# First stage with loads, norm copy and decay in another order; last stage with maximum rows by transposes and key stacks sent ahead of query parts

## The chip, the cores and the metric

The kernel runs on 1 core of one Trainium2 chip. The metric is the device time of one execution in microseconds (us). Engines: TensorE (PE in the profile, PEld for its weight loads), VectorE (DVE), ScalarE (ACT), GpSimd (POOL), and SyncE (SP), which here issues DMAs only.

## The reference

The input x has 4 batches of 256 tokens by 256 channels, the context 4 batches of 1601 tokens by 256. Six blocks follow, each added to x behind a layer norm:

- L0 attention (RWKV-like, 32 heads of 8 channels). Token shift mixes give r, k, v, g. Within a chunk of 128 tokens the scores `rc @ kc` are multiplied by `w_mat`, and a state carries over to the second chunk:

```
w = jnp.exp(-jnp.exp(time_decay))
pw = w.reshape(Hh, 1, 1) ** jnp.maximum(i - j - 1, 0)[None]
w_mat = jnp.where(i > j, pw, jnp.where(i == j, u.reshape(Hh, 1, 1), jnp.zeros((), x.dtype))).reshape(1, Hh, Q, Q)
att = rc @ kc * w_mat
```

- L0 cross attention, linear, 16 heads: the features relu and exp of the keys of 1601 context tokens are summed with the values once per batch.
- L0 mixture of 8 experts with top-p weights.
- L1 fast-weight attention, L1 cross attention (16 heads of 16 channels, a softmax over 1601 context tokens), and L1 feed-forward with weights from a 16-entry table.

## The kernel before

The program is a chain of three blocks, each with the instruction order of every engine written out by hand and joined by semaphores (`Signal(i, k)` is the count that says that step k of batch i is done).

**First stage** (`attention_and_context`, 0 to about 240 us). The loop runs over 5 rounds i: the front of batch i (norm, mixes, projections, scores, sums over 13 context tiles) is interleaved with the back of batch i-1 (group norm, output, linear cross attention). Before round 0, SP issues x (1 MB), the identity, 8 small tensors of the decay (`decay_list`), 10 small constants (`consts_list`), the context of batch 1 and two experts; ACT issues nine weights and the context of batch 0. `w_mat` is the tile `decay`, [128, 32 heads, 128]. GpSimd writes the exponents (L203, two halves of 16 heads), ACT takes the exponential of a half in one instruction (L327), GpSimd multiplies by `strict` (L208), DVE adds the diagonal in 16 instructions of 128x128 per half (L562). DVE's `decayed` (L476) multiplies the scores by it. A context tile p is: 4 matmuls into `ctx_bank` (L682), ACT's k_neg, v_ones and k_exp (L247, L251, L252), DVE's k_feat (L435), and sums (L694). The matmuls of tile p wait until v_ones and k_feat of tile p-1 are there, since there is one bank.

**Middle** (`experts`, about 240 to 640 us): not touched.

**Last stage** (`fast_weights_softmax_and_lut`, from about 640 us). Per batch, 16 heads go in 4 groups of 4 heads. Keys and queries are split into three bf16 parts; 6 products of parts are stacked in partitions 0 to 95 of `k_stack` and `q_stack` (`STACK` = 96, from DRAM, by DMAs of SP), and partitions 96 to 98 (`DEEP` = 99) hold ones and three bf16 parts of the negated maximum of each row. A group has 26 steps. Step t does two score matmuls (L2229) that ACT turns into probabilities (L1798, L1802); between them TensorE computes the scores of the next group once more, in the other orientation (`max_scores`, L2205, 32 units up to step 20), and DVE reduces them (`chunk_maxes`, L1970). At step 20 DVE splits the maxima in three parts (`max_parts`), at step 22 TensorE turns them (`max_rows`, L2213) and DVE copies 12 partitions x 256 to `max_row` (L1992); step 24 waits for this copy, since it writes the same bank. SP then puts the 12 rows into `q_stack` by 3 DMAs (L1593, `stack_max`), and step 0 of the next group waits for them (`max_stacked`). The steps also carry work of the batch ahead (`ahead_step_at`: norm, fast weights, queries up to step 44, keys in 8 chunks from step 46, L2137, values from step 65, L2149) and behind (`behind_step_at`). Batches 1 and 2 are a hardware loop; batch 0 has nothing behind it and batch 3 nothing ahead.

SP's order in `body`, per group g: wait for step 16 of g, first half of the key stacks of group g+2 (6 DMAs, L1570); wait for `max_row`, 3 DMAs of the maximum rows of g+1; wait for the last step of g, second half of the key stacks; after g = 0 `write_q` and `stack_q` of the next batch (L1576, L1587), which wait for the query parts of step 44; after g = 1 the 8 `write_k` (L1560).

Of the kernel before, what the change touches and what calls it, by code (L numbers as in the profile page):

```python
# [6 lines left out]
BF16 = mybir.dt.bfloat16  # L7
F32R = mybir.dt.float32r
I32 = mybir.dt.int32
ALU = mybir.AluOpType  # L10
# [3 lines left out]
P = 128  # L14
# [35 lines left out]
def attention_and_context(nc, d, x_all, ident, scratch, landing, expert_in):  # L50
# [7 lines left out]
    with ExitStack() as ctx:  # L58
# [16 lines left out]
        def q_bank(n):  # L75
# [38 lines left out]
        const_in, decay_in, x_in = sig("a_const_in"), sig("a_decay_in"), sig("x_in")  # L114
        weights_in, kv_weights_in, ctx_in = sig("a_weights_in"), sig("kv_weights_in"), [sig(f"ctx_in{n}", 16) for n in range(2)]
        zeroed, logw_ready, decay_arg, decay_exp, decay_strict, decay_ready = (sig("a_" + n) for n in (
            "zeroed", "logw_ready", "decay_arg", "decay_exp", "decay_strict", "decay_ready"))
# [26 lines left out]
        def x_of(i):  # L144
            return x_all[:, TOK * i:TOK * (i + 1), :]

        decay_list = [(logw, d["time_decay"].partition_broadcast(P)), (delta, d["delta"]), (strict, d["strict"]), (diag, d["diag"]),
                      (faaaa, d["faaaa"].partition_broadcast(P)), (logw_col, d["decay_col"]), (token_row, d["token_row"]),
                      (token_left, d["token_left"])]
        consts_list = [(maa[n], d["maa_" + n]) for n in "krvg"] + [(mask8, d["mask8"]), (blk8, d["blk8"]), (sum_mask, d["sum_mask"]), (bg_row, d["bg_row"]),  # L150
                       (gamma, d["gamma"].partition_broadcast(P)), (beta, d["beta"].partition_broadcast(P))]

        with nc.Block() as block:
            @block.sync
            def _(sp):
                sp.dma_start(x_all[:], d["x"].rearrange("b (j p) c -> p (b j) c", p=P)).then_inc(x_in.sem, 16)
# [17 lines left out]
            def _(pool):  # L174
# [24 lines left out]
                pool.wait_ge(decay_in.sem, 16 * len(decay_list))  # L199
                pool.wait_ge(logw_ready.sem, 2)  # L200
                for e in range(KT):
                    heads = slice(e * 16, (e + 1) * 16)
                    pool.tensor_tensor(decay[:, heads, :], delta[:].unsqueeze(1).to_broadcast([P, 16, P]),  # L203
                                       logw[:, heads].unsqueeze(2).to_broadcast([P, 16, P]), ALU.mult).then_inc(decay_arg.sem, 1)
                for e in range(KT):
                    heads = slice(e * 16, (e + 1) * 16)
# [14 lines left out]
            def _(act):  # L221
# [7 lines left out]
                for name in ("WoT", "XWqT", "XWgT", "XWoT"):  # L229
                    load(name)  # L230
# [2172 lines left out]
```

## Time and profile before

| | us |
|---|---|
| median of 3 runs | 1375.59 (1375.36 to 1378.21) |
| the profiled execution | 1374.81 |
| its span, first to last instruction | 1373.0 |
| PE busy | 1158.1 (84%) |
| DVE busy | 813.4 (59%) |
| ACT busy | 593.4 (43%) |
| POOL busy | 267.6 (19%) |
| mean granted TensorE clock | 0.934 of full speed |

A row of the timeline gives the start in us from the span's beginning, the duration in us, engine, line, operation, output<-inputs, sizes, the number of merged instructions, and in brackets how long the engine stood idle before it and what it waited for. Matmuls are pipelined, so a duration includes the time until the last result is out; the next matmul starts earlier.

### The profile page before, as it was taken

To read this page: it belongs to the slowest core of one execution; us is meant where nothing else is said; L and a number is where in the kernel's file an instruction comes from. 1 tells how busy PE (TensorE), PEld (TensorE's weight loads), DVE (VectorE), ACT (ScalarE), POOL (GpSimd) and SP (SyncE) were. 2 spreads that over 40 slices of the span, in tenths; PEclk is the share of its full clock that TensorE was granted. 3 is DMA by queue.
4 is the path that set the end of the run, shared out by engine and by line. 5 is a ranking of instruction groups with operands and counts; after the bars stand their busy time and mean duration, and the time that the engine had idled before them with its cause. 6 is when DMAs were issued, how large, how long until landed. Compare 5 with 4: busy or idle time off the path is not lost.

```text
span 1373.0 us, 20408 instructions
## 1 busy us (share of the span) xinstructions
PE 1158.1 (84%) x7136; PEld 748.2 (54%) x7136; DVE 813.4 (59%) x1724; ACT 593.4 (43%) x1123; POOL 267.6 (19%) x245
## 2 busy tenths in 40 slices
PE   3789898966989999996878889887998879988886
PEld 2355555544878888885424435443654436543455
DVE  2745455444567777775466846774676746766622
ACT  2232424222265555553414455544543445445530
POOL 3300000002455555533500031001300012000000
PEclk9899999995999999998878999998999989999997
DMA  9010100002111111101371043323322233233000
GB/s 316 1 49 1 48 1 1 1 0 70 47 47 47 47 47 47 39 28 64 89 138 26 24 90 73 91 37 66 90 42 78 37 66 92 41 90 52 8 9 8
DMA packets 63787, 73.71 MB, mean 54 GB/s; under 512 B 12265, under 2 KB 50346, under 8 KB 63682
## 3 DMA queue, kind: packets, MB, share of 16 engines
q1 hardware_dynamic: 60690, 66.45, 19.6%
q10 hardware_dynamic: 2992, 5.90, 1.2%
q8 instruction: 60, 0.98, 0.3%
q14 instruction: 45, 0.37, 0.1%
HBM read 59.69 MB, written 12.46 MB: 53 GB/s over the span
## 4 chain that ended last, share of the span: by engine, by line
PE 21%; issue 12%; DVE 12%; DMA 3%; SPq 2%; ACT 1%; POOL 1%; DVEq 0%; POOLq 0%; ACTq 0%
DVE chunk_max L1970 7%; PE c_bank L2243 3%; PE c_bank L2229 3%; PE c_bank L2055 3%; PE c_bank L2205 3%; PE c_bank L2137 3%; PE c_bank L2149 2%; DMA q_stack<-max_row 2%; PE c_bank L2187 1%; DVE c_den L1997 1%; PE c_bank L2160 1%; SPq L1587 1%; PE c_bank L2096 1%; SPq L1593 1%; DMA q_parts<-q_part 1%
## 5 line engine op out<-in xcount | busy, mean ns | idle before, releaser
L1798 ACT ACTIVATE probs<-c_bank 128x512 f32<-128x512 f32 x384 | 224.2, 599 | 285.3 <-PE c_bank L2229 282.5
L1970 DVE TENSOR_REDUCE chunk_max<-c_bank 128x1 f32<-128x512 f32 (+1 forms) x512 | 264.7, 568 | 134.8 <-PE c_bank L2205 133.0
L2205 PE MATMUL c_bank<-k_stack,q_stack 96*128 96x512 bf16 (+1 forms) x512 | 173.4, 367 | 27.8 <-DVE chunk_max L1970 21.8
L2229 PE MATMUL c_bank<-q_stack,k_stack 99*128 99x256 bf16 (+1 forms) x832 | 160.0, 283 | 36.6 <-DMA q_stack<-max_row 23.9
L2229 PEld LDWEIGHTS c_bank<-q_stack,k_stack 99*128 99x128 bf16 (+1 forms) x832 | 74.1, 102 | 125.3 <-issue 41.0
L2243 PE MATMUL c_bank<-probs,c_v 128*32 128x256 f32 (+1 forms) x1664 | 118.9, 401 | 3.2 <-ACT c_den L1787 1.9
L998 PE MATMUL b_bank<-lnT_hi,w_hi 128*128 128x512 f32 x256 | 104.7, 409 | 7.4 <-DVE h_full L1232 6.7
L2205 PEld LDWEIGHTS c_bank<-k_stack,q_stack 96*128 96x128 bf16 x512 | 52.0, 103 | 97.8 <-DVE chunk_max L1970 73.1
L999 PE MATMUL b_bank<-lnT_lo,w_hi 128*128 128x512 f32 x256 | 102.8, 402 | 0.0
L1000 PE MATMUL b_bank<-lnT_hi,w_lo 128*128 128x512 f32 x256 | 102.6, 401 | 0.0
L1049 POOL TENSOR_TENSOR h_lo<-h_full,h_hi 128x512 fp32r<-128x512 f32 x64 | 85.7, 1340 | 68.8 <-ACT h_hi L1096 68.8
L1227 DVE SCALAR_TENSOR_TENSOR b_g_silu<-b_g_tanh,b_bank 128x512 f32<-128x512 f32 x64 | 43.9, 685 | 71.6 <-ACT b_g_tanh L1091 71.6
L1666 POOL TENSOR_TENSOR c_var_eps<-c_mean_var,c_eps 128x2 f32<-128x2 f32 x12 | 2.3, 194 | 396.2 <-DVE c_mean_var L1846 396.1
L1096 ACT CAST h_hi<-h_full 128x512 fp32r<-128x512 f32 x64 | 39.8, 622 | 92.0 <-DVE h_full L1232 92.0
L998 PE MATMUL b_bank<-w_hi,h_hi 128*128 128x256 f32 x256 | 73.6, 287 | 4.3 <-POOL h_lo L1049 4.3
L435 DVE SCALAR_TENSOR_TENSOR k_feat<-a_ctx_bank,k_exp 128x256 f32<-128x256 f32 (+1 forms) x52 | 22.0, 423 | 90.6 <-ACT k_exp L252 89.0
L1040 POOL TENSOR_TENSOR w_lo<-landing,w_hi 128x1024 fp32r<-128x1024 f32 x24 | 57.4, 2393 | 85.8 <-ACT w_hi L1060 85.0
L247 ACT ACTIVATE k_neg<-a_ctx_bank 128x256 f32<-128x256 f32 (+1 forms) x52 | 19.9, 382 | 124.9 <-PE a_ctx_bank L682 124.9
L999 PE MATMUL b_bank<-w_lo,h_hi 128*128 128x256 f32 x256 | 73.5, 287 | 0.0
L1000 PE MATMUL b_bank<-w_hi,h_lo 128*128 128x256 f32 x256 | 73.4, 287 | 0.0
L2243 PEld LDWEIGHTS c_bank<-probs,c_v 128*32 128x32 f32 (+1 forms) x1664 | 44.0, 112 | 49.0 <-issue 21.9
L682 PE MATMUL a_ctx_bank<-a_XWkvT,lut_all 128*128 128x512 f32 (+1 forms) x104 | 54.0, 645 | 17.7 <-DVE k_feat L435 17.6
(277 smaller groups left out, 2155.3 us busy)
## 6 DMA issues: line engine op xcount, KB each, us to landing
k_stack<-k_parts SPq DMA_DIRECT2D x96, 128.0 KB, 4.3
k_parts<-k_part SPq DMA_DIRECT2D x24, 384.0 KB, 3.0
k_stack<-k_parts SPq DMA_DIRECT2D x96, 72.1 KB, 2.7
c_ctxT<-in_ctxT SPq DMA_DIRECT2D x4, 1601.0 KB, 6.8
landing<-in_gateT SPq DMA_DIRECT2D x8, 512.0 KB, 4.0
landing<-in_upT SPq DMA_DIRECT2D x8, 512.0 KB, 4.9
landing<-in_downT SPq DMA_DIRECT2D x8, 512.0 KB, 5.8
a_ctxT<-in_ctxT SPq DMA_DIRECT2D x2, 1601.0 KB, 9.6
```

The costliest lines, as they stand in the source:

```text
L682: last = pe.matmul(ctx_bank[0:m, :], ctxT[i % 2][:, k, p * P:p * P + m], w["XWkvT"][:, k, :], start=(k == 0), stop=(k == KT - 1))
L998: pe.matmul(dst, hi, moving_hi, start=first, stop=False)
L999: pe.matmul(dst, hi, moving_lo, start=False, stop=False)
L1000: return pe.matmul(dst, lo, moving_hi, start=False, stop=last)
L1040: pool.tensor_tensor(w_lo[:, e, n], w_in[:, e, n], w_hi[:, e, n].bitcast(F32), ALU.subtract).then_inc(w_lo_ready[e].sem, 1)
L1049: pool.tensor_tensor(h_lo[:, h % 2, c], h_full[:, u % 2], h_hi[:, h % 2, c].bitcast(F32), ALU.subtract).then_inc(h_lo_ready.sem, 1)
L1227: dve.scalar_tensor_tensor(g_silu[:, u % 2], g_tanh[:, u % 2], 1.0, bank[u % 2][:], ALU.add, ALU.mult).then_inc(gate_silu.sem, 1)
L1798: act.activation(probs[:, (g * PAIRS + b) % 2, t % 4].rearrange("p t s -> p (t s)"), score_bank(g, t)[:], ACT.Exp).then_inc(prob_ready.sem, 1)
L1970: dve.tensor_reduce(chunk_max[:, u % (2 * GROUP), c:c + 1], bank[MAX_BANKS[n % 3]][:, 0:width(c)], AX.X, ALU.max).then_inc(max_read.sem, 1)
L2205: pe.matmul(bank[MAX_BANKS[n % 3]][:, 0:width(c)], q_stack[0:STACK, g * GROUP + h, j * P:(j + 1) * P], k_stack[0:STACK, g % 2, h, c * CHUN ...
L2229: last = pe.matmul(score_bank(g, t)[0:m, e * SEQ:(e + 1) * SEQ], k_stack[0:DEEP, g % 2, h, tile * P:tile * P + m], q_stack[0:DEEP, g * GRO ...
L2243: last = pe.matmul(bank[6][32 * h:32 * h + 32, 0:SEQ], v_all[0:m, tile, (g * GROUP + h) * (HD + 1):(g * GROUP + h) * (HD + 1) + 32], probs ...
```

## The change

First stage. SP loads x of batch 0 alone, the identity, the 8 decay tensors in another order and 6 constants; gamma, beta, sum_mask, bg_row, the rest of x and four weights (before on ACT's queue) come after `lnT_ready(0, 1)` on the semaphore `late_in`, the context of batch 1 and the experts after the third projection. TensorE no longer waits for the constants before its first transpose; the projections of batch 0 stand ahead of context tile 0. GpSimd's decay passes are gone: ACT takes 16 exponentials of 128x128 per half with the head's exponent as scale; DVE builds a mask (diagonal times bonus, plus strict) in the tile `att` and multiplies once per half. In batch 0 the context tiles alternate between two banks.

```
-                sp.dma_start(x_all[:], d["x"].rearrange("b (j p) c -> p (b j) c", p=P)).then_inc(x_in.sem, 16)
+                sp.dma_start(x_of(0), d["x"][0].rearrange("(j p) c -> p j c", p=P)).then_inc(x_in.sem, 16)
...
+                sp.wait_ge(*lnT_ready(0, 1))
+                for t, src in late_list:
+                    sp.dma_start(t[:], src).then_inc(late_in.sem, 16)
+                sp.dma_start(x_all[:, TOK:, :], d["x"][1:].rearrange("b (j p) c -> p (b j) c", p=P)).then_inc(late_in.sem, 16)
+                for name in LATE_WEIGHTS:
+                    sp.dma_start(w[name][:], d[name].rearrange("(k p) n -> p k n", p=P)).then_inc(late_in.sem, 16)
...
+                sp.wait_ge(*proj_psum(0, 3))
                 load_ctx(1)
...
+                def decay_part(e):
+                    for h in range(e * 16, (e + 1) * 16):
+                        last = act.activation(decay[:, h, :], delta[:], ACT.Exp, scale=logw[:, h:h + 1])
+                    last.then_inc(decay_exp.sem, 1)
...
+                def decay_mask(e):
...
+                    dve.tensor_tensor(att[:, e, :, :], diag[:].unsqueeze(1).to_broadcast(each), heads, ALU.mult).then_inc(decay_bonus.sem, 1)
+                    dve.wait_ge(decay_bonus.sem, e + 1)
+                    dve.tensor_tensor(att[:, e, :, :], att[:, e, :, :], strict[:].unsqueeze(1).to_broadcast(each), ALU.add).then_inc(decay_mask_ready.sem, 1)
...
+            return chain_bank if i == 0 and p % 2 else ctx_bank
...
+                        read = n - 1 if i == 0 else n
+                        if read >= 1:
+                            pe.wait_ge(v_ones_ready.sem, read)
+                            pe.wait_ge(k_feat_ready.sem, read)
...
-                        pe.wait_ge(weights_in.sem, 16 * 8)
+                        pe.wait_ge(weights_in.sem, 16 * 4)
```

DVE's order in batch 0: mixes k, r, v, g; mask 0; `decays` (products of r and k); mask 1; context 0, context 1; `gate_silu`; scaling of gamma and beta; state; context 2; then as before. ACT's: norm copy; decay tables; projections; 16 exponentials; context 0 and 1; tanh; 16 exponentials; context 2.

Last stage. The three bf16 parts of the maxima lie beside each other per head. TensorE transposes them, [128, 3] to [3, 128], for 4 heads and 2 token tiles into partitions 96 to 98 of the score bank as bf16, and DVE copies 3 partitions x 1024 into `q_stack`. `stack_max`, `max_row` and the semaphore `max_stacked` are gone. SP's `write_q` and `stack_q(i + 1, 0)` stand in group 1, behind the first half of the key stacks, not behind group 0.

```
-                    dve.tensor_copy(max_row[:], rows_bank(g)[0:PARTS * GROUP, 0:SEQ]).then_inc(max_row_ready.sem, 1)
+                    dve.tensor_copy(q_stack[STACK:DEEP, g * GROUP:(g + 1) * GROUP, :], rows_bank(g)).then_inc(max_row_ready.sem, 1)
...
-                    for j in range(TOK):
-                        last = pe.matmul(rows_bank(g)[0:PARTS * GROUP, j * P:(j + 1) * P],
-                                         max_part[:, j].rearrange("p n h -> p (n h)"), ident_b[:], start=True, stop=True)
+                    for h in range(GROUP):
+                        for j in range(TOK):
+                            last = pe.transpose(rows_bank(g)[:, h, j * P:(j + 1) * P], max_part[:, j, h, :], ident_b[:])
...
-                        pe.wait_ge(*max_stacked(i, 48 * (g + 1)))
+                        pe.wait_ge(*max_row_ready(i, g + 1))
...
-                        if g + 1 < GROUPS or more:
-                            stack_max(*following(i, g))
+                        if more and g == 1:
+                            write_q(i + 1)
+                            stack_q(i + 1, 0)
                         if g + 2 < GROUPS or more:
                             sp.wait_ge(*score_psum(i, (g + 1) * STEPS))
                             stack_k(ni, ng, 1)
-                        if more and g == 0:
-                            write_q(i + 1)
-                            stack_q(i + 1, 0)
-                        elif more and g == 1:
+                        if more and g == 1:
                             for u in range(2 * CHUNKS):
                                 write_k(i + 1, u)
```

## Rows read from the trace of the kernel before

**Rows 1.** View of waits: who waited for whom, us in total, times, longest.

```profile
PE a_ctx_bank L682 <- DVE k_feat L435: 24.2, 16, 9.5
...
PE c_bank L2229 <- DMA q_stack<-max_row: 23.9, 8, 6.5
```

**Rows 2.** Timeline of PE: the score matmuls of a group's step 0.

```profile
722.72 0.61 PE L2229 MATMUL c_bank<-q_stack,k_stack 99*128 99x256 bf16 x2 [3.50 <-DMA q_stack<-max_row]
...
801.71 0.61 PE L2229 MATMUL c_bank<-q_stack,k_stack 99*128 99x256 bf16 x2 [6.10 <-DMA q_stack<-max_row]
...
954.38 0.61 PE L2229 MATMUL c_bank<-q_stack,k_stack 99*128 99x256 bf16 x2 [6.46 <-DMA q_stack<-max_row]
...
1124.87 0.60 PE L2229 MATMUL c_bank<-q_stack,k_stack 99*128 99x256 bf16 x2 [6.05 <-DMA q_stack<-max_row]
...
1268.67 0.39 PE L2229 MATMUL c_bank<-q_stack,k_stack 99*128 99x256 bf16 x2 [0.41 <-DMA q_stack<-max_row]
```

**Rows 3.** Timeline of SP's queue ahead of the stall at 801.71.

```profile
789.64 2.69 SPq L1587 DMA_DIRECT2D q_stack<-q_parts  x6
792.37 2.77 SPq L1570 DMA_DIRECT2D k_stack<-k_parts  x6
795.18 1.83 SPq L1593 DMA_DIRECT2D q_stack<-max_row  x3
```

**Rows 4.** Windows: length, busy PE PEld DVE ACT POOL, granted clock, DMA share, GB/s.

```profile
801.70:806.30 4.60, 4.59 (x17) 1.76 (x17) 1.91 (x3) 1.55 (x3) 0.00 (x0) 0.50 0.52 104
954.40:963.20 8.80, 8.80 (x31) 4.09 (x32) 4.41 (x7) 4.40 (x9) 2.26 (x2) 0.50 0.25 76
1124.90:1134.00 9.10, 9.10 (x32) 4.29 (x33) 4.71 (x7) 4.71 (x10) 2.26 (x2) 0.50 0.31 88
```

**Rows 5.** Timeline: the maximum rows and what stands behind them.

```profile
718.84 0.38 PE L2213 MATMUL c_bank<-ident_b,max_part 128*12 128x128 bf16 x2 [1.36 <-DVE max_part L1986]
...
790.70 0.28 PE L2213 MATMUL c_bank<-ident_b,max_part 128*12 128x128 bf16 x2
...
791.02 0.41 DVE L1992 CAST max_row<-c_bank 12x256 bf16<-12x256 f32 x1 [2.68 <-PE c_bank L2213]
...
792.95 0.60 PE L2229 MATMUL c_bank<-q_stack,k_stack 99*65 99x256 bf16 x4
```

**Rows 6.** Timeline: transposes, and DVE instructions that read PSUM.

```profile
734.89 0.60 PE L2050 MATMUL c_bank<-ident,c_lnx 128*128 128x128 f32 x4
...
643.91 1.09 PE L2050 MATMUL c_bank<-ident,c_lnx 128*128 128x128 f32 x4 [5.21 <-DVE c_lnx L1851]
...
69.41 1.23 DVE L476 TENSOR_TENSOR att<-a_quad,decay 128x1024 f32<-128x1024 f32 x1
...
1028.34 0.69 DVE L1957 SCALAR_TENSOR_TENSOR gu<-c_f_silu,c_bank 128x512 f32<-128x512 f32 x1
```

**Rows 7.** Timeline of the first stage, 0 to 70 us.

```profile
17.99 0.68 ACT L319 ACTIVATE r_decay<-token_row,logw_col 128x128 f32<-128x128 f32 x2
...
23.31 1.09 PE L646 MATMUL a_y_bank<-ident,a_lnx 128*128 128x128 f32 x4 [23.31 <-DMA beta<-in_beta]
...
31.48 2.42 ACT L260 ACTIVATE r_head<-a_quad,mask 128x512 f32<-128x512 f32 x4 [1.14 <-PE a_quad L653]
...
41.74 9.70 DVE L562 SCALAR_TENSOR_TENSOR decay<-diag,faaaa,decay 128x128 f32<-128x128 f32 x16
...
51.48 2.36 DVE L476 TENSOR_TENSOR att<-a_quad,decay 128x1024 f32<-128x1024 f32 x2
...
54.08 4.28 DVE L562 SCALAR_TENSOR_TENSOR decay<-diag,faaaa,decay 128x128 f32<-128x128 f32 x16
```

**Rows 8.** View of DMAs, 0 to 70 us: KB, us from issue to landing.

```profile
token_left<-in_token_left SPq DMA_DIRECT2D x1, 0.5 KB, 10.8
```

**Rows 9.** Timeline of PE: context tiles at the end of the first batch.

```profile
77.71 1.96 PE L682 MATMUL a_ctx_bank<-a_XWkvT,lut_all 128*128 128x512 f32 x4 [1.28 <-DVE k_feat L435]
79.50 0.63 PE L694 MATMUL a_sum_bank<-v_ones,k_feat 128*128 128x136 f32 x4
```

More of the change, by code:

```diff
@@ L198, in _ @@
                 root_of_var(0, 0)
[L199 to L206, printed above, removed]
-                    pool.wait_ge(decay_exp.sem, e + 1)
-                    pool.tensor_tensor(decay[:, heads, :], decay[:, heads, :], strict[:].unsqueeze(1).to_broadcast([P, 16, P]),
-                                       ALU.mult).then_inc(decay_strict.sem, 1)
-                pool.wait_ge(const_in.sem, 16 * len(consts_list))
                 pool.wait_ge(tables_ready.sem, 4)
@@ L339, in _ @@
                         context(i, 0)
+                    if i >= 1 and front:
                         keep_projections(i)
-                    if i == 0:
-                        decay_part(0)
                     if front:
@@ L575, in _ @@
                         mixes(i, "vg")
+                    if i == 0:
+                        dve.wait_ge(decay_in.sem, 16 * len(decay_list))
+                        decay_mask(0)
+                        dve.wait_ge(tables_ready.sem, 2)
+                        decays(i)
+                        decay_mask(1)
+                    if front:
                         context(i, 0)
@@ L581, in _ @@
                         context(j, 10)
+                    if front and i >= 1:
+                        decays(i)
                     if front:
-                        decays(i)
                         context(i, 1)
                         gate_silu(i)
+                    if i == 0:
+                        scale_gamma()
+                    if front:
                         keep_state(i)
@@ L837, in _ @@
                         context(j, 9)
+                    if i == 0:
+                        project(i)
+                        project_left(i)
+                        pe.wait_ge(kv_weights_in.sem, 16)
                     if front:
                         context(i, 0)
+                    if front and i >= 1:
                         project(i)
                         project_left(i)
+                    if front:
                         context(i, 1)
@@ L1588, in stack_q @@
                             row += HD
-                def stack_max(i, g):
-                    sp.wait_ge(*max_row_ready(i, g + 1))
-                    for n in range(PARTS):
-                        sp.dma_start(q_stack[STACK + n:STACK + n + 1, g * GROUP:(g + 1) * GROUP, :],
-                                     max_row[n * GROUP:(n + 1) * GROUP, :]).then_inc(max_stacked.sem, 16)
                 def load_ctx(i):
@@ L1618, in ahead @@
                     load_ctx(i + 1)
-                    stack_max(i, 0)
                 def body(i, first, more):
```

113 lines of the change are left out of this document (57 added, 56 removed).

## The prediction

> **What bounds the kernel now.** I read the list of waits first, because a kernel whose TensorE is busy 84% of the span moves only where TensorE stands still. Two entries touch what is edited [rows 1]: the score matmuls (L2229) wait 23.9 us in 8 waits for the DMA that puts the maximum rows into q_stack, and the context matmuls of the first stage (L682) wait 24.2 us in 16 waits for DVE's k_feat. Beside them TensorE's first transpose waits 23.3 us for the last of 18 small loads [rows 7]. The timeline of TensorE then places the 23.9 us [rows 2]: 3.50 us at 722.7 and 6.10, 6.46 and 6.05 us at 801.7, 954.4 and 1124.9; the other four are 0.4 to 0.5 us each. So of 16 group boundaries three are expensive, always from group 1 to group 2 of a batch. The timeline of SP's queue shows why there [rows 3]: 6 query DMAs (789.6), 6 key DMAs (792.4) and only then, at 795.18, the 3 DMAs of the maximum rows, whose copy had been ready since 791.4 [rows 5]. The view by windows shows what follows each of the three stalls: TensorE is 100% busy but at a granted clock of 0.50 (1.2 GHz) for 4.6, 8.8 and 9.1 us [rows 4]. For the first stage I read its timeline [rows 7, 9] and the landing times [rows 8].
>
> **Last stage.** (a) The stalls. After the change the rows reach q_stack by a DVE copy, and the wait at a group's step 0 is on that copy, on which step 24 already waits two steps earlier. The three stalls go: 6.10+6.46+6.05 = 18.6 us. What is late next there? SP now sends the key stacks of the next-but-one group right behind step 16, before it waits for the query parts (ready at 787), so they are there by about 792, ahead of 795.6 (801.71 less 6.10), where the next group can begin. ACT and DVE stood idle during the stall, so nothing of theirs is moved into the open. I take all of it.
>
> (b) The clock. In the 4.6+8.8+9.1 = 22.5 us at half clock TensorE was the pacing engine (busy 4.59, 8.80, 9.10 [rows 4]); at full clock the same work takes half, 11.2 us less. It stood idle for 6 us before each; without that gap I see no reason for the fall. DVE's maxima (busy 4.71 of 9.10) would be near their own pace, so I take 9; the ends are 0 and 11.2.
>
> (c) The first group: 722.72 is 3.9 us behind the start of the row matmuls (718.84 [rows 5]); the new path is 8 transposes plus a copy, some 2.3 us: 1.5 gained. The other boundaries gain at most their 0.4 us wait each, in batch 3 and between batches, 1.5 together.
>
> (d) What is added. Two matmuls (0.28 us for both, and the next instruction starts 0.21 behind their start [rows 5]) become 8 transposes of 3 columns against the bf16 identity. No such row exists; the nearest are the pair itself (0.105 each) and the f32 transposes of 128 columns, 0.60 us for 4 with the pipeline's tail, so 0.11 to 0.15 each [rows 6]. Eight by 0.055 (half of the pair's, for narrower weights) to 0.15 is 0.44 to 1.2 us, extra 0.23 to 1.0 per group; I take 0.45, nearest to the pair's row (8 by 0.08 is 0.66, less the 0.21). It counts only where TensorE paces, about 10 of 16 groups: 4.5 us lost (2 to 16). The Trainium skill speaks against this step (TensorE: Matmul & The Clock Gate, Part 4: PE-mode transpose): a bf16 transpose is given as about 275 ns inside a kernel, and as not counting as activity for the clock. By it eight would take 2.2 us (estimate) and 16 groups some 32 us more; this kernel's f32 transposes at 0.60 us for four speak against the 275 ns. What it would do here is rival E.
>
> The copy: 3 partitions x 1024 elements instead of 12 x 256 (0.41 us [rows 5]). DVE's time goes by elements per partition: 0.69 us for 512 and 1.23 for 1024 from PSUM in f32 [rows 6]. bf16 is not in the rows; between 0.69 and 1.23, taken 1.1. Behind it stand the next maxima, which can't start before the group does, and TensorE's step 24, which waits for it. At 790.7 the rows begin and the score pair of step 24 starts at 792.95; the new copy ends at 790.7+0.8+0.3+1.1 = 792.9: covered by one key matmul pair per step. In batch 3 and in the last group of batch 0, with no such filler, step 24 slips by about 0.9 us and eats the 0.4 us gained by the missing DMA; I cost those at nothing. The skill would have it cheaper (VectorE: DVE Perf Modes, Why PSUM operands drop a tier): a PSUM source caps f32 at one element a cycle but leaves bf16 at two. By it the copy takes about 0.65 us (estimate) and these boundaries would gain some 0.4 us each.
>
> Last stage: 18.6+9+1.5+1.5-4.5 = 26 us gained, between 8 and 31.
>
> **First stage.** Durations from [rows 7]. Before: TensorE's first transpose and DVE's mixes wait for all 18 small loads until 23.3; DVE multiplies decay scores for the first time at 51.48, behind 16 small instructions that took 9.70 us beside GpSimd's own pass over the same size (the second 16, alone, took 4.28).
>
> After: SP issues 16 DMAs ahead of the wait instead of 18 plus 7 big ones, with 256 KB of x instead of 1 MB in front. Issue ends near 8.3. token_left took 10.8 us to land behind the full queues [rows 8]; with some 0.8 MB less in front (TensorE's 4 weights too now come later) I take 5: const_in at 13.5 (bounds 11 and 19). From there: difference and mixes (0.69 by the 512-element row of [rows 6], then two of 256 elements each, 0.8) give mix_k at 15.1 and mix_g at 17.6. The three projections and the left one: TensorE is cold now, 2048 columns take 1.79 us start to start at full clock (77.71 to 79.50 [rows 9]) and twice that cold, so 3.6+1.8+1.8: values ready 22.5. ACT: r_head 2.42 and the copy of v end at 24.0; then the new 16 exponentials of 128x128. L319 shows two in 0.68 us; I take 0.30 each, 4.8 us (bounds 4.3 and 5.4): 28.8. DVE meanwhile does mask 0 (two passes of 2048, each 2.2 by the slope of the 0.69 and 1.23 rows), the decays and mask 1, all before 29.4, so it is hidden behind ACT. Context 0 and 1 end at 31.1, TensorE waits there, then the gate projection, tanh at 34.1, second 16 exponentials to 38.9, context 2's feature at 40.5, one product of 2.2 instead of the 16 instructions, and the first decay multiplication at 42.8 instead of 51.5. The second loses another 3 us, since the second 16 instructions (4.28) become 2.2 and no k_feat wait of 9.5 stands before context 4. So 8.7+3 = about 12 us are gained when the steady rhythm begins. If const_in lands at 19 it is 6; if at 11, 14. GpSimd's passes are gone; nothing is put in their place.
>
> The late loads (2.2 MB from about 10 us) drain by 20 to 24 us; DVE needs them at 35. They would cost something only beyond that.
>
> **Tail of the first batch.** Five context tiles stand alone there with a period of 3.70 us: matmuls from 77.71 to 79.50 (1.79), sums 0.63, and 1.28 us of waiting for k_feat [rows 9]. With two banks, the matmuls of a tile go ahead of the sum of the one before, and k_feat, ready 0.63+1.28 = 1.9 us after its matmuls, is just there when those are done: period about 1.8+0.44 = 2.24 (matmuls, and sums of 4 by 136 columns), 1.46 less, for 5 tiles 7 us (0 to 9). Only batch 0 gets this.
>
> First stage: 12+7 = 19 us gained, between 6 and 24.
>
> **Sum.** The profiled execution took 1374.8 us (span 1373.0 plus 1.8 around it). 1374.8-26-19 = 1329.8. The median of the runs is 0.8 us above the profiled execution, so 1330.
>
> **Rivals.** A: in the last stage a new wait takes the old one's place, for the key stacks or the part slots (ACT's k_full waits for a written slot from the fifth chunk on, and the chunks now come 6 us sooner while SP still has 6 key DMAs before them). For it: q_stack and k_stack DMAs fill the queue just there (6 take 2.8 us to issue, and more to land). Against it: the slot is asked for six steps later. It would return half of the 27.6 us of (a) and (b): 1344. B: the first stage is bound by ACT and by landing times rather than by the removed work; 32 exponentials at the upper price and const_in at 19 leave 6 of 12, and the tail only half: 1330+6+4 = 1340, and 1346 if both bounds are met. E: the eight transposes take what the f32 ones took at half clock, 1.09 us for four [rows 6], so 2.2 us a group, 1.95 more than the pair: 16 times that is 31 instead of 4.5, 1357. For it: a switch to transposes of 3 columns is in no row. Against it: 0.60 for four in the steady part of this stage. C, slower than before: the round of the rows itself empties TensorE at every group end. The 1.95 of E, 0.8 more for the copy, and after each such gap a stretch at half clock that costs at least 2.3 us (half of 4.6): 5.1 per group. It outweighs the forecast's gain and its 4.5 from (45+4.5)/16 = 3.1 us per group on; at 5.1 the time is 1330+16x5.1-4.5 = 1407. Against it: the boundary at 1268.67 had a wait of 0.41 and its pair took 0.39, against 0.61 at the half clock behind the long stalls [rows 2]. D: the rows were hidden in 12 of 16 groups, so only the stalls themselves count and no clock comes back: 1339.
>
> **Numbers.** Forecast 0.52, A 0.12, B 0.15, D 0.11, E 0.04, C 0.03; 0.03 for things not thought of. The likeliest is 1330; downwards both bounds together give 1374.8-31-24 = 1320, and a little beyond; upwards A, B and D reach 1346, and A with B 1354. The range is 1317 to 1352. A measurement of this kernel tells about 0.2% from no change: faster 0.95, same 0.015, slower 0.035.
>
> **What would show it.** No TensorE wait above 1 us before L2229 at a group's step 0, and clock 1.00 behind it; 8 transposes within 1.2 us and a copy near 1.1; TensorE's first transpose before 11 us; the first decay multiplication near 43; context tiles at the end of batch 0 every 2.2 us. The forecast is wrong if the group from 801.7 begins no earlier relative to its batch, if that first multiplication comes after 47, or if the groups of batch 3 grow from 27 us.

## The result, and the profile of the changed kernel

The changed kernel takes **1336.16 us** (median of 4 runs, 1335.76 to 1344.09) against 1376.85 (1375.36 to 1378.21) for the kernel before, run beside it: a ratio of 0.9718, 95% interval 0.968 to 0.9757. The profiled execution took 1336.15 us with a span of 1334.4, so 38.7 us less than that of the kernel before, where the prediction has 45 and a time of 1330.

The head of the page of the changed kernel (busy time, share of the span, instructions):

```profile
span 1334.4 us, 20542 instructions
PE 1157.8 (87%) x7232; PEld 754.1 (57%) x7232; DVE 815.9 (61%) x1698; ACT 598.9 (45%) x1153; POOL 251.5 (19%) x241
```

PE's busy time did not move (1158.1 before): what went is its idle time. The list of waits of the changed kernel (us in total, times, longest), for the entries that answer to [rows 1]:

```profile
PE a_sum_bank L724 <- DVE k_feat L442: 12.3, 7, 3.2
PE a_ctx_bank L712 <- DVE k_feat L442: 9.6, 11, 1.8
...
PE c_bank L2253 <- DVE q_stack L2016: 1.8, 5, 0.8
```

Of the 23.9 us before the score matmuls 1.8 are left. The 24.2 us of the context matmuls are 9.6, but part of that wait has only moved, since with two banks it is the sums of a tile that wait for `k_feat`. In the kernel before they waited 6.0 us:

```profile
PE a_sum_bank L694 <- DVE k_feat L435: 6.0, 4, 2.2
```

So the waits of both for `k_feat` went from 30.2 to 21.9 us.

**Last stage.** The boundary from group 1 to group 2 of batch 0, where [rows 2] has the wait of 6.10 us, on PE, DVE and SP of the changed kernel (timeline):

```profile
782.25 0.61 PE L2238 MATMUL c_bank<-ident_b,max_part 128*3 128x128 bf16 x8
783.75 0.38 PE L2253 MATMUL c_bank<-q_stack,k_stack 99*128 99x256 bf16 x2
...
787.32 0.38 PE L2253 MATMUL c_bank<-q_stack,k_stack 99*128 99x256 bf16 x2
782.89 0.70 DVE L2016 COPY q_stack<-c_bank 3x1024 bf16<-3x1024 bf16 x1 [4.57 <-PE c_bank L2238]
770.94 2.65 SPq L1605 DMA_DIRECT2D k_stack<-k_parts  x6
777.02 1.30 SPq L1611 DMA_DIRECT2D q_parts<-q_part  x2
779.97 2.69 SPq L1622 DMA_DIRECT2D q_stack<-q_parts  x6
```

Step 0 of group 2 (787.32) has no bracket: no idle time ahead of it. The eight transposes take 0.61 us and the copy 0.70. SP issues the key stacks at 770.9, where before they stood behind the query stacks at 792.4 [rows 3]. The windows that answer to [rows 4] (the last columns are the granted clock, the DMA share and GB/s):

```profile
787.30:792.00 4.70, 4.59 (x31) 2.37 (x29) 3.35 (x6) 3.92 (x9) 2.44 (x3) 1.00 0.52 149
929.90:939.00 9.10, 8.98 (x59) 4.51 (x58) 6.95 (x11) 7.18 (x16) 5.88 (x6) 1.00 0.40 125
```

The clock is 1.00 where it was 0.50, and 59 matmuls pass in 9.1 us where 31 passed in 8.8.

I measured a group from one start of the row transposes (L2213 before, L2238 after) to the next. Three intervals carry the gain: 46.57, 48.55 and 48.22 us became 38.45, 38.46 and 38.46, together 28.0 us. Three others that are at clock 1.00 throughout in both traces (30.4, 41.1 and 41.1 us before) grew by 0.33 or 0.34 us, which is the price of eight transposes for two matmuls. The first interval became 1.8 us shorter, the three of batch 3 0.6, 0.6 and 0.5. The other intervals changed by -2.0 to +3.0 us; most of them have stretches of lower clock in one trace or both, and they differ as much between executions of one kernel. From its first score in the other orientation (701.30 before, 693.21 after) to the end the stage takes 641.2 us instead of 671.7: 30.5 less.

**First stage.** The timeline of the changed kernel, to be read against [rows 7]:

```profile
8.35 1.08 PE L675 MATMUL a_y_bank<-ident,a_lnx 128*128 128x128 f32 x4 [8.35 <-DVE a_lnx L413]
17.70 3.75 PE L682 MATMUL a_quad<-mix_k,a_WkT 128*128 128x256 f32 x8 [8.27 <-DVE mix_k L432]
21.25 3.02 PE L682 MATMUL a_quad<-mix_r,a_WrT 128*128 128x256 f32 x8
24.10 1.89 PE L690 MATMUL a_quad<-a_WvT,mix_v 128*128 128x256 f32 x8
...
34.31 3.31 PE L690 MATMUL a_quad<-a_WgT,mix_g 128*128 128x256 f32 x8
27.12 4.80 ACT L326 ACTIVATE decay<-delta,logw 128x128 f32<-128x128 f32 x16
15.95 0.69 DVE L450 TENSOR_TENSOR diff<-a_lnT 128x512 f32<-128x512 f32 x1 [7.75 <-DMA blk<-in_blk]
44.28 2.28 DVE L581 TENSOR_TENSOR decay<-decay,att 128x2048 f32<-128x2048 f32 x1
46.60 2.36 DVE L483 TENSOR_TENSOR att<-a_quad,decay 128x1024 f32<-128x1024 f32 x2
```

The first transpose starts at 8.35 instead of 23.31, but DVE then waits 7.75 us for the last constant, and three projections take 3.0 to 3.8 us where the one of v takes 1.89. The first decay multiplication is at 46.60. The end of batch 0, with the token-shift difference that VectorE computes for round 1 (`diff`, the input of the mixes), in the changed kernel and then before:

```profile
68.95 1.88 PE L712 MATMUL a_chain_bank<-a_XWkvT,lut_all 128*128 128x512 f32 x4
...
71.13 1.88 PE L712 MATMUL a_ctx_bank<-a_XWkvT,lut_all 128*128 128x512 f32 x4
...
80.90 0.69 DVE L450 TENSOR_TENSOR diff<-a_lnT 128x512 f32<-128x512 f32 x1 [0.61 <-ACT a_lnT L240]
```

```profile
94.24 0.69 DVE L443 TENSOR_TENSOR diff<-a_lnT 128x512 f32<-128x512 f32 x1 [0.61 <-ACT a_lnT L241]
```

The context tiles that stand alone start at 68.95, 71.13, 73.31 and 75.49: a period of 2.18 us instead of 3.70 [rows 9]. The difference comes at 80.90 instead of 94.24: 13.3 us gained, constant until 264 us. In the last round of the stage the distance shrinks to 7.0 us, and the clock is lower there in the changed kernel. The distance is taken at the gated sum (VectorE's product of the gate and the attention sums, once per batch): from the third to the fourth, 277.18 to 321.22 us before, the kernel before takes 44.04 us and the changed one 50.36. Windows of the changed kernel:

```profile
280.00:290.00 10.00, 9.28 (x28) 6.00 (x28) 3.11 (x8) 1.86 (x5) 0.09 (x1) 0.68 0.00 0
290.00:300.00 10.00, 6.50 (x24) 4.54 (x24) 1.93 (x5) 2.42 (x7) 0.81 (x2) 0.83 0.01 2
300.00:310.00 10.00, 7.64 (x22) 4.70 (x21) 1.24 (x3) 1.23 (x2) 0.00 (x0) 0.67 0.00 0
```

and of the kernel before, where the same work is 7 to 13 us later:

```profile
290.00:300.00 10.00, 6.75 (x28) 4.43 (x28) 4.83 (x12) 2.73 (x7) 0.89 (x2) 1.00 0.00 0
300.00:310.00 10.00, 5.29 (x25) 3.44 (x25) 2.48 (x6) 2.77 (x6) 0.00 (x0) 1.00 0.01 2
```

So the two traces leave three questions: which half of the last stage's edit took the stalls away, whether the half clock came from them, and whether the first stage's edit itself costs 6 us of clock.

### The profile page after: what moved, and what is told of

Its sections match the earlier page's. It is cut to its first block, busy times and chain, and to the rows that moved or that the text cites. A ratio compares the mean times of both kernels' runs of the same rounds, so it can differ in the third digit from the quotient of the medians.

```text
span 1334.4 us, 20542 instructions
## 1 busy us (share of the span) xinstructions
PE 1157.8 (87%) x7232; PEld 754.1 (57%) x7232; DVE 815.9 (61%) x1698; ACT 598.9 (45%) x1153; POOL 251.5 (19%) x241
## 4 chain that ended last, share of the span: by engine, by line
PE 23%; DVE 13%; issue 13%; ACT 1%; POOL 1%; DMA 1%; SPq 0%; DVEq 0%; POOLq 0%; ACTq 0%
DVE chunk_max L1996 7%; PE c_bank L2267 4%; PE c_bank L2161 3%; PE c_bank L2253 3%; PE c_bank L2079 3%; PE c_bank L2229 3%; PE c_bank L2173 2%; PE c_bank L2211 1%; DVE c_den L2021 1%; PE c_bank L2184 1%; PE c_bank L2120 1%; PE c_bank L2238 1%; PE c_bank L2085 1%; DMA sel<-in_sel 1%; DVE c_stats L1867 1%
## 5 line engine op out<-in xcount | busy, mean ns | idle before, releaser
L2229 PE MATMUL c_bank<-k_stack,q_stack 96*128 96x512 bf16 (+1 forms) x512 | 170.4, 361 | 28.1 <-DVE chunk_max L1996 22.1
L2253 PE MATMUL c_bank<-q_stack,k_stack 99*128 99x256 bf16 (+1 forms) x832 | 158.0, 279 | 11.5 <-ACT probs L1824 6.9
L1034 PEld LDWEIGHTS b_bank<-lnT_hi,w_hi 128*128 128x128 f32 x256 | 49.3, 193 | 24.2 <-issue 7.4
```

The costliest lines, as they stand in the source:

```text
L1034: pe.matmul(dst, hi, moving_hi, start=first, stop=False)
L2229: pe.matmul(bank[MAX_BANKS[n % 3]][:, 0:width(c)], q_stack[0:STACK, g * GROUP + h, j * P:(j + 1) * P], k_stack[0:STACK, g % 2, h, c * CHUN ...
L2253: last = pe.matmul(score_bank(g, t)[0:m, e * SEQ:(e + 1) * SEQ], k_stack[0:DEEP, g % 2, h, tile * P:tile * P + m], q_stack[0:DEEP, g * GRO ...
```

## Experiments

The kernels of one group ran on one chip and share the runs of the kernel before: 1377.72 us for e1 to e4, 1378.94 for e5 to e8, 1379.54 for e9 to e12; between groups the ratios are compared. Single executions of one kernel spread over 5 to 15 us, so the traces decide more here than the medians.

### Which part of the last stage's change: e1, e3, e4, e10

**e1** is the kernel before with all of the last stage's part, **e3** with the order alone:

```
                             stack_k(ni, ng, 0)
+                        if more and g == 1:
+                            write_q(i + 1)
+                            stack_q(i + 1, 0)
                         if g + 1 < GROUPS or more:
                             stack_max(*following(i, g))
...
-                        if more and g == 0:
-                            write_q(i + 1)
-                            stack_q(i + 1, 0)
-                        elif more and g == 1:
+                        if more and g == 1:
```

**e4** has the transposes and the copy but SP's old order. **e10** is the changed kernel with the rows by matmuls and DMA again (the new order and the first stage's part stay).

> The kernel before with the last stage's part of the change alone (transposes, copy, key stacks ahead of query parts); the first stage is untouched. Theory: the two parts add, so this gains what the last stage's row-matmul starts show in the two traces, 30.5 us, of which 28.0 at the three boundaries from group 1 to group 2: 1346 us, between 1344 and 1348. Rival: the last stage's gain depends on the shifted start (phase of the clock), then 1349 to 1355.

> The kernel before; only SP's order is changed: query parts and query stacks of the next batch stand in group 1 behind the first half of the key stacks and ahead of the 3 DMAs of the maximum rows. The rows still go by matmuls, copy to max_row and DMA. Theory 1 (the order alone did it, since the rows waited behind 12 DMAs that came after the wait for the query parts): the three long waits shrink to that of 3 DMAs, about 1 us each, and the clock stays at 1.00: 24 to 27 us gained, 1349 to 1352. Theory 2 (the rows must leave the queue): with the query DMAs still ahead of the rows in the queue the wait of 6 us stays: 1374 to 1377.

> The kernel before; only the rows' way is changed (8 transposes and a DVE copy, no DMA), SP's order keeps the query parts and query stacks of the next batch right behind group 0, ahead of the key stacks of group 3. Theory 1 (the rows' DMA was the only late thing): the three long waits go, 26 to 30 us gained, 1346 to 1350. Theory 2 (the key stacks stand in the same queue behind the query parts and are late next): a wait for k_stack of about 3 us at the same three boundaries, with a stretch at half clock behind it: 10 to 18 us gained, 1358 to 1366.

> The changed kernel without the transposes: the first stage's part and SP's new order, but the maximum rows go by two matmuls, a copy and 3 DMAs as before. Theory 1 (the order alone removed the stalls, the transposes add 0.33 us in each group that TensorE paces and gain 1.7 us once and 0.5 us in each group of batch 3): within 3 us of the changed kernel's 1334 to 1340. Theory 2 (both halves are needed): 1350 or more.

| | median (range), us | ratio to before, 95% | the three intervals, us | wait at the boundary, us |
|---|---|---|---|---|
| before (intervals and waits of its trace) | 1377.72 (1371.79 to 1387.08) | | 46.6, 48.6, 48.2 | 6.1, 6.5, 6.1 |
| e1 | 1354.5 (1349.5 to 1357.55) | 0.9825 (0.9762 to 0.9889) | 38.5, 38.5, 38.5 | none |
| e3 | 1352.43 (1344.49 to 1354.66) | 0.9808 (0.974 to 0.9876) | 38.1, 38.6, 38.6 | at most 0.3 |
| e4 | 1373.62 (1368.01 to 1378.44) | 0.9971 (0.9941 to 1.0001) | 43.6, 46.6, 49.1 | 3.3, 3.8, 5.4 |
| e10 | 1339.48 (1335.08 to 1340.98) | 0.9702 (0.9665 to 0.9738) | 38.1, 38.6, 38.6 | at most 0.3 |

The order alone does it, as theory 1 of e3 said. In e3 the rows still go by DMA, and still behind the query stacks (SP's queue of e3, then its row copy and its step 0):

```profile
786.13 2.66 SPq L1570 DMA_DIRECT2D k_stack<-k_parts  x6
792.43 0.93 SPq L1576 DMA_DIRECT2D q_parts<-q_part  x2
795.00 2.69 SPq L1587 DMA_DIRECT2D q_stack<-q_parts  x6
797.73 1.82 SPq L1593 DMA_DIRECT2D q_stack<-max_row  x3
796.38 0.41 DVE L1992 CAST max_row<-c_bank 12x256 bf16<-12x256 f32 x1 [2.68 <-PE c_bank L2213]
800.81 0.39 PE L2229 MATMUL c_bank<-q_stack,k_stack 99*128 99x256 bf16 x2
```

The rows leave 1.66 us after their matmuls began (797.73 less 796.07) instead of 4.48 (795.18 less 790.70), with 6 transfers right ahead of them instead of 12, and TensorE has no idle time before step 0 (0.3 us at most at the other two boundaries). Taken the other way round, e4 shows that the transposes alone gain next to nothing (the interval of its ratio includes 1), since another transfer is late in the same place (timeline of e4's PE and SP, and the window behind its second boundary):

```profile
954.74 0.61 PE L2193 MATMUL c_bank<-k_stack,q_stack 96*128 96x512 bf16 x1 [3.84 <-DMA k_stack<-k_parts]
791.89 2.69 SPq L1586 DMA_DIRECT2D q_stack<-q_parts  x6
794.62 7.26 SPq L1569 DMA_DIRECT2D k_stack<-k_parts  x12
954.70:963.70 9.00, 8.96 (x31) 4.28 (x32) 4.97 (x8) 4.13 (x9) 2.42 (x3) 0.50 0.34 94
```

That is the mechanism of rival A, with the half clock behind it, and dearer than I expected of e4: about 4 us gained instead of 10 to 18, since the waits were up to 5.4 us and not 3. e10 against the changed kernel run again (e5 below: 1339.59 us, ratio 0.9697 to 0.976) confirms it from the other side: no difference that can be told.

e1 missed its expectation of 1344 to 1348, and 1354.5 lies where its rival stood. Part of this is ahead of the edited code: its profiled execution reached the last stage at 709.35 us and not at 701.30, although the two programs are the same up to there. The rest is in the stage, which took 646.4 us: 25.3 less and not 30.5. The stage itself differs between executions. With the code of before it took 671.7, 670.1 (e8) and 670.0 us (e2); with the transposes and the new order 641.2, 646.4 (e1), 642.5, 646.1, 648.0, 640.8 and 642.4 us (e5, e6, e7, e11, e12). The means are 670.6 and 643.9, so 26.7 us is the better measure of the gain, and 30.5 came from a pair at its high end.

The transposes add nothing that can be told: with the rows by DMA and the new order the stage took 644.4 (e3) and 643.0 us (e10), within the range of the seven.

### Is the half clock a consequence of the wait: e9

The three waits stay, and TensorE is kept busy in them:

```
                     n = g * STEPS + t
+                    if t == 0 and g == 2 and more:
+                        pe.wait_ge(*prob_ready(i, n - 1))
+                        for _ in range(24):
+                            pe.matmul(score_bank(g, 0)[:, :], q_stack[0:STACK, g * GROUP, 0:P], k_stack[0:STACK, g % 2, 0, 0:CHUNK], start=True, stop=True)
                     if t == 0:
```

> The kernel before with 24 matmuls that nobody reads (96 partitions, 512 columns, bf16) on TensorE at the start of group 2 in batches 0 to 2, before its wait for the DMA of the maximum rows; by the bf16 score matmuls of the same shape they fill some 5 us of the three waits of 6.1, 6.5 and 6.1 us. Theory 1 (the idle gap brings the half clock behind it): the waits stay by their sum, the clock behind them is 1.00, and the three group intervals go from 46.6, 48.6 and 48.2 to 44 to 45 us: 8 to 11 us gained, about 1368. Theory 2 (the fall of the clock has another cause, such as DMA traffic or the load of key matmuls): half clock as before, 0 gained or 1 to 2 us lost.

Measured: 1366.1 us (1361.89 to 1370.93), ratio 0.9903 (0.9867 to 0.9938). The first boundary in e9's timeline and the windows behind the first two:

```profile
800.65 5.34 PE L2223 MATMUL c_bank<-k_stack,q_stack 96*128 96x512 bf16 x24
806.68 0.39 PE L2233 MATMUL c_bank<-q_stack,k_stack 99*128 99x256 bf16 x2 [0.69 <-DMA q_stack<-max_row]
806.60:811.00 4.40, 4.32 (x29) 2.36 (x29) 2.98 (x5) 2.97 (x6) 0.03 (x1) 1.00 0.46 104
956.00:965.00 9.00, 8.74 (x49) 4.36 (x47) 4.91 (x8) 4.90 (x12) 1.96 (x2) 1.00 0.43 107
```

The real work starts again 6.0 us late (806.68 less 800.65), as before, but at clock 1.00. The intervals are 44.2, 43.6 and 44.1 us: 2.4, 4.9 and 4.2 less than before, 11.5 together, and still 5 to 6 more than in e3. The clock behind the stalls was a third to two fifths of what they cost (9.4 us by the intervals of e3, 11.5 by e9, of 28.1), and the idle gap brought it down, since only the gap was filled. The sizes vary between executions: e2 and e8, which also have the last stage of before, have waits of 4.4, 5.9 and 4.5 and of 4.0, 6.6 and 4.3 us, their three intervals are 25.2 and 23.0 us longer than those of e3, and 10.3 and 8.1 of this is not waiting.

### The first stage: e2, e8, e5, e7

**e2** is the kernel before with the first stage's part of the change. **e8** is the kernel before with only the two alternating banks of the context tiles. **e5** is the changed kernel again. **e7** moves one load in it:

```
-                act.dma_start(ctxT[0][:, :, :], d["ctxT"][0].rearrange("(k p) s -> p k s", p=P)).then_inc(ctx_in[0].sem, 16)
...
+                        act.dma_start(ctxT[0][:, :, :], d["ctxT"][0].rearrange("(k p) s -> p k s", p=P)).then_inc(ctx_in[0].sem, 16)
```

The new line stands behind ScalarE's norm copy of batch 0.

> The kernel before with the first stage's part of the change alone. Theory: 13.3 us gained up to 265 us, of which 6 are given back between 265 and 315 us at a lower granted clock: net 7 to 8, 1368 to 1369 us. Rival: the fall of the clock there belongs to that one execution and is no consequence of the edit: 13 gained, 1363 us, and the granted clock between 265 and 315 us is 1.00 as before.

> The kernel before with one part of the change: the context tiles of batch 0 alternate between two banks. Theory: the five tiles that stand alone go from a period of 3.70 us to 2.2, 6 to 7.5 us gained at the first transpose of round 1 (92.98 us before). Rival: the earlier tiles, which stand between decay work, gain nothing or the sums that now come one tile later hold ScalarE and VectorE up: 3 to 5 us gained. The whole kernel by theory 1369 to 1372, if the clock in the rest is as before.

> The changed kernel once more, as the measure for the kernels run beside it. Executions of code that is the same up to 700 us took 44.0, 51.1, 48.7 and 44.0 us for the stretch from the third to the fourth sum of gated attention on VectorE (277 to 321 us in the kernel before), with a lower granted clock in the two long ones; the changed kernel took 50.4 there. Theory 1 (the fall of the clock there comes and goes by itself): this execution may show 44 to 51. Theory 2 (the new timing brings it about): 50 again, granted clock below 0.8 somewhere between 265 and 315 us. Median 1334 to 1342 by either.

> The changed kernel with the load of batch 0's context (1.6 MB on ScalarE's queue) issued behind the norm copy rather than at the start. Theory 1 (the constants land at 15.9 instead of the 13.5 that the prediction took because the big loads fill the DMA engines): constants in at 11 to 13, the first decay multiplication at 42 to 44 instead of 46.6, 3 to 5 us faster unless the context then comes late. Theory 2 (the landing is set by SP's own issue order and by the loads of the weights): no change at the constants, 0 to 1 us, and the context tiles 1 to 3 us later.

| | median (range), us | ratio to before, 95% | difference of round 1 at, us | last round, 3rd to 4th gated sum, us |
|---|---|---|---|---|
| before (trace) | | | 94.24 | 44.04 |
| e1, e3, e4, e9 (first stage as before) | | | 94.06, 95.96, 95.22, 94.34 | 51.10, 48.71, 44.08, 51.11 |
| e8 | 1370.5 (1367.73 to 1376.47) | 0.9951 (0.9926 to 0.9976) | 86.97 | 45.58 |
| e2 | 1366.46 (1357.36 to 1371.25) | 0.9902 (0.9869 to 0.9936) | 82.20 | 50.28 |
| after (trace) | | | 80.90 | 50.36 |
| e5 | 1339.59 (1333.32 to 1343.6) | 0.9728 (0.9697 to 0.976) | 78.41 | 45.37 |
| e10 | see above | | 80.39 | 45.76 |
| e7 | 1333.41 (1328.31 to 1338.88) | 0.9677 (0.9641 to 0.9713) | 76.40 | 45.67 |

The last column answers the third question. The same code gives 44.0, 44.1, 45.6, 48.7, 51.1 and 51.1 us in the old form (e8 has it too in this round) and 50.4, 50.3, 45.4, 45.8 and 45.7 in the new one, with means of 47.4 and 47.5; the long ones have a lower granted clock. e1, which has the old first stage, in its windows:

```profile
280.00:290.00 10.00, 7.85 (x20) 4.33 (x20) 3.83 (x9) 1.70 (x4) 0.00 (x0) 0.66 0.00 0
290.00:300.00 10.00, 6.71 (x19) 3.97 (x19) 4.47 (x14) 2.46 (x7) 0.00 (x0) 0.69 0.00 0
```

So the 6.3 us that the pair of traces shows as given back are no effect of the edit: the kernel before happened to have the good case in its profile, the changed one the bad. That the edit costs them was my theory in e2's expectation, and it fell, although e2's median, 1366.46, lies between the theory (1368 to 1369) and its rival (1363) and its own profile has the bad case.

Up to round 1 the five executions with the old code have a mean of 94.8 us, the five with the whole new code (after, e2, e5, e10, and e6 below, whose additions come later) 80.7: 14.1 us gained. e8 gives the banks' share, as expected: 94.24 less 86.97 is 7.3, and 7.8 from the mean. No run separates the earlier loads from the new way to the decay tile.

e7 brings the constants from 15.95 to 12.48 us and the first decay multiplication from 46.60 to 42.05, where the prediction had it (42.8). The big load in front had held the small ones up: in e7, e11 and e12, which issue it later, the difference of batch 0 starts at 12.5, 11.9 and 12.1 us, in the five with the load in front at 15.8 to 17.4. At round 1 e7 has 76.40 and e11, with the same code up to there, 77.59, against 78.4 to 82.2: 3.7 us between the means. The whole kernel is 6 us faster than e5 by the medians, but the two intervals overlap.

### Keeping TensorE busy in the first stage: e6, e11, e12

**e6** is the changed kernel with matmuls that nobody reads in the idle gaps of the last round, **e11** has e6 and e7 together, **e12** adds 12 more at the start:

```
+                def busy(n):
+                    for _ in range(n):
+                        pe.matmul(q_bank(3), ident[:], wide(w["WkT"]), start=True, stop=True)
...
                         norm_transposed(i)
+                    if i == 0:
+                        for _ in range(12):
+                            pe.matmul(q_bank(3)[:, 0:P], ident[:], ident[:], start=True, stop=True)
+                    if alone:
+                        busy(1)
```

> The changed kernel with matmuls that nobody reads (identity by a weight, 512 columns, f32, into a free bank) in TensorE's idle gaps of the last round of the first stage, 250 to 320 us. Theory 1 (idle gaps there let the clock fall, and this costs 6 us in executions where it does): the clock stays at 1.00, the stretch takes 44 us or less, 5 to 8 us faster than the changed kernel beside it. Theory 2 (the stretch is bound by VectorE and ScalarE and only coincides with the clock): no gain, or 1 to 3 us lost to the added matmuls standing ahead of real ones.

> The changed kernel with both additions: the unread matmuls in the last round of the first stage and the load of batch 0's context behind the norm copy. The two act in different stretches, so their gains against the changed kernel add where they are real: 3 to 4 us at the first transpose of round 1 (76.4 us) and 0 to 6 in the last round, 1327 to 1331. If the 6 us that each seemed to gain were the clock's own spread between executions: 1333 to 1336.

> The kernel with both additions and 12 more unread matmuls (128 columns, f32) on TensorE between its first transposes and the projections, 9.6 to 14 us, where it stands idle for 4.6 us. Theory 1 (the idle gap is why the first projection takes 3.75 us for what takes 1.89 later): k and r projections take 3.8 us instead of 5.6, and 1 to 2 us are gained up to the first transpose of round 1. Theory 2 (the loads of weights or the start of the kernel hold it back): 3.75 us again, 0 gained or 0.5 lost.

| | median (range), us | ratio to before, 95% | difference of round 1 at, us | last round, us |
|---|---|---|---|---|
| e6 | 1333.27 (1330.22 to 1336.66) | 0.9676 (0.9645 to 0.9707) | 81.39 | 45.62 |
| e11 | 1329.29 (1322.8 to 1332.42) | 0.9632 (0.9595 to 0.9668) | 77.59 | 45.62 |
| e12 | 1327.45 (1324.13 to 1328.87) | 0.9613 (0.9577 to 0.9649) | 72.48 | 45.62 |

In e6 the clock is 1.00 in every window from 250 to 310 us, and the stretch takes 45.62 us in all three kernels, where unfilled executions had 44.0 to 51.1. It is a bound rather than a gain: 1.6 us worse than the best unfilled case, 5.5 better than the worst, so my 5 to 8 us holds only against the bad case. The start is clearer. PE of e12:

```profile
9.27 3.92 PE L869 MATMUL a_quad<-ident 128*128 128x128 f32 x24
13.83 1.97 PE L682 MATMUL a_quad<-mix_k,a_WkT 128*128 128x256 f32 x8 [0.64 <-DVE mix_k L432]
15.63 1.89 PE L682 MATMUL a_quad<-mix_r,a_WrT 128*128 128x256 f32 x8
...
27.30 1.89 PE L690 MATMUL a_quad<-a_WgT,mix_g 128*128 128x256 f32 x8
```

and of e11:

```profile
13.65 3.60 PE L682 MATMUL a_quad<-mix_k,a_WkT 128*128 128x256 f32 x8 [4.05 <-DVE mix_k L432]
17.09 1.89 PE L682 MATMUL a_quad<-mix_r,a_WrT 128*128 128x256 f32 x8
...
29.27 3.62 PE L690 MATMUL a_quad<-a_WgT,mix_g 128*128 128x256 f32 x8
```

The first projection took twice its time because TensorE had been idle before it: 3.5 to 3.75 us in the seven executions that have the new first stage without the 12 matmuls, 1.97 with them. Of the 5.1 us between e11 and e12 at round 1, 1.5 stand here (17.09 less 15.63). Another 2.2 stand at the gate projection, which takes 3.62 us in e11 and 1.89 in e12, both behind 3.22 us of idle time: the first decay multiplication is at 41.87 in e11 and at 38.17 in e12. The last 1.4 come behind it. The gate took 2.8 to 3.6 us in all those seven; whether e12 owes its 1.89 to them, one trace can't settle. By the medians e12 is 1.8 us ahead of e11, with intervals that overlap. e12 is the fastest version that I ran: 1327.45 us, whose ratio's interval lies below that of the changed kernel (e5, 0.9697 to 0.976), each taken against the kernel before that ran beside it.

## Why the prediction was right, and where its steps missed

The time lies in the range and 6 us above the forecast, between the forecast and rival B. Over the executions the last stage gained 26.7 us where the prediction has 26, and the first 14.1 where it has 19: together 40.8, and the medians differ by 40.7 (39.4 for e5). So the last stage's sum came out, and the first stage's was 5 us too large. The profiled pair alone has 30.5 and 8.1 (13.3 less 6.3 plus 1.1), and would have put both in the wrong place.

**(a), the stalls: the gain right, its cause half right.** 18.6 us were taken, and the waits went. Beside the queue's order, which the prediction read from [rows 3], it gave the copy in the DMA's place as the reason; e3 and e10 show that the order alone suffices, and e4 that without it rival A comes true. The sentence that the key stacks would be in time was the one that carried the weight.

**(b), the clock: right.** 9 us were predicted. The three intervals are 28.1 us longer than those of e3; less 18.6 of waiting that leaves 9.4, and e9 finds 11.5 when the gap is filled. Rival D, by which no clock comes back, is out.

**(c) and (d), the small terms: near.** 1.8 us in the first interval for 1.5, but the next interval, at a lower clock, is 1.4 us longer in the same pair of traces (41.4 for 40.0), so little of it is left. 0.33 us per group for 0.45. The Trainium skill's 275 ns for a transpose inside a kernel (TensorE: Matmul & The Clock Gate, Part 4: PE-mode transpose) would be 2.2 us for eight, an estimate; the row has 0.61 us for all eight at 782.25, so the measurement decides against it here. Rivals E and C took the same 2.2 us for the eight, from the half-clock row of [rows 6]; even where the eight ran at half clock (710.77) they took 1.01 us, and TensorE's waits for the copy before step 0 are 0.8 us at most.

**The copy: mis-sized, with little effect.** 1.1 us taken, 0.70 measured. The Trainium skill's rule (VectorE: DVE Perf Modes, Why PSUM operands drop a tier) gave an estimate of 0.65, and the trace, with 0.70, comes near it. I had left the bf16 copy between two f32 rows and taken the upper side. The prediction also treats the boundaries of batch 3 in two ways: (c) counts up to 0.4 us each for them, the paragraph on the copy nothing. They gained 0.5 to 0.6 us each, so the 1.5 of the sum was the better entry.

**The last stage as a whole:** 26 predicted, 30.5 in the pair of traces, 25.3 in e1, 26.7 between the means.

**First stage, the twelve: the step that failed.** The difference at round 1 gained 14.1 us where 12 and 7 stood. The banks gave their 7 (7.3 to 7.8, period 2.18 for 2.24), so some 6.5 are left for the 12. The chain behind the constants was right in its order and its pieces: 4.80 us for 16 exponentials (4.8 predicted), 2.29 for a pass of the mask (2.2), 2.28 for the product (2.2). Two terms were too small. The constants landed at 15.95 instead of 13.5, because I took the big loads in front of them for lighter than they are; e7 takes one of those out of the way and finds 12.48. And more work ran at half pace than the one projection that I had charged. The one of r took 3.02 us instead of 1.8 here (1.9 to 3.2 in seven executions). The gate's took 3.31, behind a second idle gap, 3.22 us for the context tiles, in which the prediction has TensorE wait too but charges no clock:

```profile
33.51 1.01 PE L724 MATMUL a_sum_bank<-v_ones,k_feat 128*128 128x136 f32 x4 [3.22 <-DVE k_feat L442]
```

Together they put the first multiplication at 46.60 instead of 42.8: 2.45 us by the constants and 1.35 by the rest of the chain. That is 3.8 of some 5 us that are missing; the remaining one or two went behind it, and no run isolates them. The prediction's own sign, a first multiplication after 47, was missed by 0.4 us in this trace and met in two others with the same code (47.89 in e2, 47.09 in e6). So the part of rival B on landing times came partly true. (Its 1346 for both bounds should be 1343 by its own terms, 1330+6+7.)

**Beyond round 1** the prediction assumed that nothing changes. This holds, but only over several executions: the pair of traces alone would have taught that 6 us are given back.

By stages the profiled pair sums to 13.3 us gained in the first stage, less 6.3 by the clock, plus 1.1 up to the last stage, plus 30.5: 38.6. By edits e1 and e2 give 1 less 0.9825 and 1 less 0.9902, 24.1 and 13.5 us of 1377.7, together 37.6, where the changed kernel has 38.8 by its ratio and 37.5 in e5. So they add, as far as intervals of some 9 and 5 us to either side can tell.

## What to carry to other kernels

The late transfer was here a matter of what stood before it in its issue queue: try the queue's order first, and follow every transfer that you move past, since the one in second place takes over the wait. Price a TensorE stall as the gap plus the stretch at half clock behind it, here half to two thirds as much again; where the gap can't be closed, matmuls that nobody reads hold the clock. When a wait shrinks, look at who waits for the same producer now: here part of the wait of the context matmuls went to the sums. Before a gain or a loss is explained that only one pair of traces shows, look for the same stretch in other executions of the same code.

## What the runs showed of the hardware that I had not expected

The stretch of the last round took 44.0 and 44.1, 45.4 to 45.8, or 48.7 to 51.1 us in executions without added matmuls, with unchanged instructions. The mean granted clock over it was 0.89 in the shortest and 0.73 in the longest. The last stage spreads in the same way, 640.8 to 648.0 us over seven executions. What decides which idle gap is followed by a fall of the clock stays open.

At the start of the kernel the granted clock doesn't tell TensorE's pace. For the window of the k projection of the changed kernel the view shows clock 1.00, while the row of the projection has 3.75 us for what e12 does in 1.97:

```profile
17.70:21.20 3.50, 3.50 (x8) 2.83 (x9) 3.50 (x7) 0.00 (x0) 0.00 (x0) 1.00 1.04 356
```

There the duration of a known instruction is the surer sign.
